# The values of the second cross-attention, made during expert routing and kept in memory

### What is the reference?

```python
# first layer, last part: 8 experts, the 2 best for each token
probs = jax.nn.softmax(h @ wg, axis=-1)
topv, topi = jax.lax.top_k(probs, K)
...
y = jnp.einsum('ebsf,efd->ebsd', h1, w2) + bb2[:, None, None, :]
moe = jnp.einsum('ebsd,bse->bsd', y, w)
return layernorm(h + moe, g2, b2)

# second layer, first part: two attentions over the context, one set of values
kv1 = (key @ kv1_w.T).reshape(B, Nk, 2, H, HD).transpose(2, 0, 3, 1, 4)
k1, v1 = (kv1[0], kv1[1])
kv2 = (key @ kv2_w.T).reshape(B, Nk, 2, H, HD).transpose(2, 0, 3, 1, 4)
k2 = kv2[0]
attn1 = jax.nn.softmax(jnp.einsum('bhqd,bhkd->bhqk', q1, k1) * SCALE, axis=-1)
attn2 = jax.nn.softmax(jnp.einsum('bhqd,bhkd->bhqk', q2, k2) * SCALE, axis=-1)
diff_attn = attn1 - lambda_full * attn2
x = jnp.einsum('bhqk,bhkd->bhqd', diff_attn, v1)
```

### What was edited?

The values of all 16 batches of the second cross-attention are now made during routing, by plain float32 matmuls (4 of 256 columns for a batch) from the context and the unsplit weights. One batch goes before the rank matmuls, one behind them, and 14 behind the small matmuls that follow; TensorE then waits until all are drained before the first block. The scalar engine drains each batch into one of two staging tiles, the sync queue stores it to memory, and loads the context of the batch four further on. In the second cross-attention the values' 12 matmuls and their drain are gone, as are the split of the value weights on GpSimd; the values of a batch are loaded from memory into one of two tiles, with a wait on the value product two batches back. Some semaphores are merged to make room (the two first constant loads share one; two of the self-attention's are replaced by VectorE's own chain).

```diff
 def kv_first(maps):
-    return [(b, m) for b in range(2) for m in range(maps)] + [(b, "v") for b in range(maps)]
+    return [(b, m) for b in range(2) for m in range(maps)] + ([(0, "v")] if maps == 1 else [])
...
     b, n = divmod(j, 2 * C)
-    item = {1: (b + 1, 0), 2: (b + 1, 1), 3: (b, "v")}.get(n)
+    item = {1: (b + 1, 0), 2: (b + 1, 1)}.get(n)
...
+        vx = at("vx", 16, [P, VT, C, SK])
+        v_made = at("v_made", 28, [P, 2, 2, D])
...
+            def load_value_context(b):
+                sp.dma_start(vx[:, b % VT], a["ctxT"][b].rearrange("p (c n) -> p c n", c=C)).then_inc(s_vx[b % VT], 16)
+            def load_values(b):
+                if b < 2:
+                    for n in range(2):
+                        sp.wait_ge(s_vmove[n], B // 2 * 16)
+                else:
+                    sp.wait_ge(st["l1x"]["pv_done"], C * (b - 1))
+                sp.dma_start(vs[:, b % 2].rearrange("p h d -> p (h d)"), v_parts[b]).then_inc(s_vmove[b % 2], 16)
...
+            for b in range(B):
+                sp.wait_ge(s_vmade, b + 1)
+                sp.dma_start(v_parts[b], v_made[:, b % 2].rearrange("p h d -> p (h d)")).then_inc(s_vmove[b % 2], 16)
+                if b + VT < B:
+                    load_value_context(b + VT)
             sp.wait_ge(s_scat, 16 * TOP * TILES)
             load_tokens(0)
...
+            def project_values(batches):
+                for b in batches:
+                    pe.wait_ge(s_vx[b % VT], (b // VT + 1) * 16)
+                    bank = ringA.to_fill(pe)
+                    for part in range(2):
+                        for c in range(C):
+                            i = pe.matmul(ps[:, bank, part * D:(part + 1) * D], vx[:, b % VT, c, part * P:(part + 1) * P],
+                                          W["l1x"][:, 3, c, :], start=(c == 0), stop=(c == C - 1))
+                    i.then_inc(s_fa, 1)
+            wait_weights("l1x")
+            project_values(range(0, V_AT[0]))
             pe.wait_ge(s_sel, 1)
...
+            project_values(range(V_AT[0], V_AT[1]))
             pe.wait_ge(s_gw, 1)
...
+            project_values(range(V_AT[1], B))
             pe.wait_ge(s_dd, ringD.fills)
+            pe.wait_ge(s_da, ringA.fills)
...
+            def drain_early_values(batches):
+                for b in batches:
+                    bank = ringA.to_drain(act)
+                    wge(act, s_vmove[b % 2], b // 2 * 16)
+                    act.activation(v_made[:, b % 2].rearrange("p h d -> p (h d)"), ps[:, bank, :], ACT.Copy).then_inc(s_da, 1)
+                    act.wait_ge(s_da, ringA.drains)
+                    act.sem_inc(s_vmade, 1)
...
             for q in range(1, 3):
                 for n in range(CH):
+                    drain_early_values(range(V_AT[1] + 2 * q - 2 + n, V_AT[1] + 2 * q - 1 + n))
                     round_weights(0, q, n)
+            drain_early_values(range(V_AT[1] + 4, B))
...
                 def values(u):
                     spread_inverse(s, u)
                     pe.wait_ge(s["pt_drained"], 2 * u + 2)
-                    pe.wait_ge(s["kv_drained"], order[u // C, "v"] + 1)
+                    pe.wait_ge(s_vmove[u // C % 2], (B // 2 + u // C // 2 + 1) * 16)
                     weigh_values(s, u)
```

More of the change, by code:

```diff
@@ L93 @@
 CT = 3
+VT = 4
+V_AT = (1, 2)
 def half_tiles(h):
@@ L132, in kv_order @@
             order += kv_half(j)
-    assert len(order) == B * (maps + 1)
+    assert len(order) == B * 2
     return {item: n for n, item in enumerate(order)}
@@ L268, in build @@
         ident = k("ident")
-        s_in = {n: sem("in_" + n) for n in ("x", "con", "vec", "rows_mask", "router")}
+        s_in = {n: sem("in_" + n) for n in ("x", "con_vec", "rows_mask", "router")}
         s_w = [sem(f"weights_in_{i}") for i in range(2)]
@@ L297, in build @@
                 "pv_done", "o_drained", "kv_drained", "ri_ready") + (() if n == "l0x" else ("p_ready",))
-                + (("kv_filled", "even_ready", "sums_ready", "r_copied", "o_scaled", "w_split") if n in ("l0x", "l1x") else ("km_ready", "max_ready", "sum_ready", "proj_filled", "proj_drained"))
+                + (("kv_filled", "even_ready", "sums_ready", "r_copied", "o_scaled", "w_split") if n in ("l0x", "l1x") else ("km_ready", "proj_filled", "proj_drained"))
                 + {"l0x": ("ctx0", "ctx1", "ctx_rounded", "ctx_split", "pt_drained2"), "l0a": ("raw_drained", "swapped_k", "swapped_q"), "l1x": ("factor_ready",)}.get(n, ())}
         s_cst = [sem(f"context_parts_moved_{i}") for i in range(CT)]
+        s_vx = [sem(f"context_in_{i}") for i in range(VT)]
+        s_vmade = sem("early_values_in_sbuf")
+        s_vmove = [sem(f"early_values_moved_{i}") for i in range(2)]
         s_qb = sem("query_biases_scaled")
@@ L390, in build @@
         ctx_parts = nc.dram_tensor("ctx_parts", (B, 2, P, C * SK), F32, kind="Internal").ap()
+        v_parts = nc.dram_tensor("v_parts", (B, P, 2 * D), F32, kind="Internal").ap()
         dk = sb("dk", [P, 8])
@@ L424, in _ @@
         def _(sp):
-            sp.dma_start(con[:], a["con"]).then_inc(s_in["con"], 16)
+            sp.dma_start(con[:], a["con"]).then_inc(s_in["con_vec"], 16)
             sp.dma_start(X[:], a["x"].rearrange("b s d -> (b s) d").rearrange("(t p) d -> p t d", p=P)).then_inc(s_in["x"], 16)
             sp.dma_start(W["l0x"][:, 0:4], a["w_l0x"].rearrange("p (w c d) -> p w c d", w=4, c=C)).then_inc(s_w[0], 16)
-            sp.dma_start(vec[:], a["vec"]).then_inc(s_in["vec"], 16)
+            sp.dma_start(vec[:], a["vec"]).then_inc(s_in["con_vec"], 16)
             sp.dma_start(maskb[:], a["mask"]).then_inc(s_in["rows_mask"], 16)
@@ L447, in load_split @@
                 else:
-                    sp.wait_ge(st["l1x"]["kv_filled"], kv_order(2)[b - CT, "v"] + 1)
+                    sp.wait_ge(st["l1x"]["kv_filled"], kv_order(2)[b - CT, 1] + 1)
                 for n, part in enumerate((ctx_hi, ctx_lo)):
@@ L501, in _ @@
             sp.dma_start(W["l1x"][:, 0:6], a["w_l1x"].rearrange("p (w c d) -> p w c d", w=6, c=C)).then_inc(s_w[1], 16)
+            sp.wait_ge(s_zero, 16)
+            for b in range(VT):
+                load_value_context(b)
             sp.wait_ge(s_w_free, 3)
             sp.dma_start(W["l1a"][:, 0], a["w_l1a"].rearrange("p (c d) -> p c d", c=C)).then_inc(s_w[0], 16)
+            for b in range(B):
[3 more added lines that the diff above has]
+                    load_value_context(b + VT)
             sp.wait_ge(s_scat, 16 * TOP * TILES)
@@ L515, in _ @@
                 load_split(b)
+            for b in range(2):
+                load_values(b)
             sp.wait_ge(st["l1x"]["qk_ready"], 8)
             sp.dma_start(w_raw[:].rearrange("p q c n -> p (q c n)"), a["w_in"]).then_inc(s_tree_w, 16)
-            for b in range(CT, B):
-                load_split(b)
-            sp.wait_ge(st["l1x"]["kv_filled"], B * 3)
+            for b in range(2, B):
+                if b + 1 < B:
+                    load_split(b + 1)
+                load_values(b)
+            sp.wait_ge(st["l1x"]["kv_filled"], B * 2)
             sp.dma_start(wout, a["w_out"]).then_inc(s_tree_w, 16)
@@ L605, in project_kv @@
                     m.then_inc(s["kv_filled"], 1)
-                pe.wait_ge(s["w_split"], 2 * (maps + 1))
+                pe.wait_ge(s["w_split"], 4)
                 for b, item in kv_first(maps):
@@ L792, in wait_weights @@
                 pe.wait_ge(s_w[WSLOT[n][0]], WSLOT[n][1])
-            pe.wait_ge(s_in["con"], 16)
+            pe.wait_ge(s_in["con_vec"], 32)
             wait_weights("l0x")
@@ L952, in _ @@
             pe.wait_ge(s_projw, 1)
-            pe.wait_ge(s["kv_drained"], 3 * B)
+            pe.wait_ge(s["kv_drained"], 2 * B)
             for pair in range(TILES // 2):
@@ L1274, in self_attention @@
                 deviation(3)
-            act.wait_ge(s_in["vec"], 16)
-            act.wait_ge(s_in["con"], 16)
+            act.wait_ge(s_in["con_vec"], 32)
+            act.wait_ge(s_in["con_vec"], 32)
             deviations(drain=False)
@@ L1335, in _ @@
                 round_weights(0, 0, n)
+            def drain_early_values(batches):
[5 more added lines that the diff above has]
+                    act.sem_inc(s_vmade, 1)
             act.wait_ge(s_router, 1)
             act.activation(router[:, 1], router[:, 0], ACT.Exp).then_inc(s_router, 1)
+            drain_early_values(range(0, V_AT[1]))
             for h in range(2):
@@ L1699, in maxes @@
                     dve.wait_ge(s["s_done"], t + 1)
-                    dve.tensor_reduce(self_max[:, t % 2, :].rearrange("p (r j) -> p r j", r=4), scores, X_AXIS, ALU.max, negate=True)\
-                       .then_inc(s["max_ready"], 1)
+                    link(dve.tensor_reduce(self_max[:, t % 2, :].rearrange("p (r j) -> p r j", r=4), scores, X_AXIS, ALU.max, negate=True))
                 def subtract_maxes(t):
-                    dve.wait_ge(s["max_ready"], t + 1)
                     wge(dve, s["pt_filled"], t - 3)
@@ L1711, in sums @@
```

(17 more changed lines are left out.)

### What did one profiled run look like?

One profiled execution on the slowest core, in us unless ns is written; L12 is line 12 of the kernel. 1 busy time (PEld: TensorE's weight loads), 2 busy tenths in 40 slices (PEclk: granted clock), 3 DMA queues, 4 the chain that ended last, 5 costly groups with the idle time before them and its releaser, 6 DMA issues.

```text
span 1023.2 us, 20063 instructions
## 1 busy us (share of the span) xinstructions
PE 844.0 (82%) x7384; PEld 699.5 (68%) x7384; DVE 765.0 (75%) x1763; ACT 591.9 (58%) x1474; POOL 158.0 (15%) x226
## 2 busy tenths in 40 slices
PE   2799998867986609999999357999999988589897
PEld 2478887555555509999999224777777766478786
DVE  5278887697487726888887566788888868699995
ACT  1588886554254405777774225788888866134323
POOL 6000001022031150000003600111111100024334
PEclk9999999979899559999999866999999987979998
DMA  9122220110500034666552303011111030000001
GB/s 370 67 95 94 94 89 17 62 63 2 227 1 3 21 122 177 239 233 228 216 206 83 93 0 124 5 40 41 43 43 43 22 117 8 1 1 1 1 9 34
DMA packets 33078, 85.26 MB, mean 83 GB/s; under 512 B 5720, under 2 KB 15456, under 8 KB 28256
## 3 DMA queue, kind: packets, MB, share of 16 engines
q1 hardware_dynamic: 27376, 75.99, 20.8%
q0 software_dynamic: 1536, 4.20, 1.3%
q10 hardware_dynamic: 4080, 3.93, 1.1%
HBM read 62.61 MB, written 19.40 MB: 80 GB/s over the span
## 4 chain that ended last, share of the span: by engine, by line
PE 57%; DVE 24%; ACT 9%; issue 4%; POOL 3%; DMA 2%; SPq 0%; ACTq 0%; DVEq 0%; POOLq 0%
PE ps L581 20%; PE ps L920 8%; PE ps L613 7%; PE ps L619 5%; PE ps L560 5%; DVE big_b L2033 3%; ACT e L1207 3%; DVE big_b L2034 3%; PE ps L627 3%; DVE mx L1628 2%; DVE big_b L2024 2%; PE ps L570 2%; DVE big_b L2038 2%; POOL moe_in L2098 2%; PE ps L773 2%
## 5 line engine op out<-in xcount | busy, mean ns | idle before, releaser
L1207 ACT ACTIVATE e<-ps,mx 128x256 f32<-128x256 f32 x256 | 119.8, 483 | 37.8 <-DVE mx L1628 37.7
L613 PE MATMUL ps<-kts,QM 32*128 32x256 f32 x768 | 95.4, 420 | 11.5 <-ACT e L1207 5.1
L1628 DVE TENSOR_REDUCE mx<-ps 128x4 f32<-128x1024 f32 x64 | 78.3, 1224 | 27.2 <-PE ps L613 26.4
L613 PEld LDWEIGHTS ps<-kts,QM 32*128 32x128 f32 x768 | 57.8, 194 | 32.6 <-issue 18.1
L581 PE MATMUL ps<-ctx_hi,kv_hi 128*128 128x256 f32 x192 | 60.2, 313 | 21.5 <-POOL ctx_lo L2064 17.2
L1893 DVE TENSOR_TENSOR w_lo<-big_a,w_hi 128x1024 fp32r<-128x1024 f32 x60 | 73.0, 1223 | 3.8 <-ACT w_hi L1329 3.7
L1360 ACT ACTIVATE gact<-ps,bb1s 128x256 f32<-128x256 f32 x120 | 50.5, 472 | 38.6 <-PE ps L581 22.0
L1329 ACT ACTIVATE w_hi<-big_a 128x1024 fp32r<-128x1024 f32 x60 | 63.2, 1060 | 16.2 <-PE ps L920 15.9
L581 PE MATMUL ps<-xb_hi,w_hi 128*128 128x256 f32 x240 | 69.1, 288 | 3.0 <-DVE xb_lo L1876 1.6
L581 PE MATMUL ps<-xb_lo,w_hi 128*128 128x256 f32 x240 | 67.6, 282 | 0.0
L581 PE MATMUL ps<-xb_hi,w_lo 128*128 128x256 f32 x240 | 67.6, 282 | 0.0
(11 more groups left out here) (237 smaller groups left out, 2579.5 us busy)
## 6 DMA issues: line engine op xcount, KB each, us to landing
big_a<-in_we SPq DMA_DIRECT2D x30, 1024.0 KB, 6.7
ctxs<-in_ctxT SPq DMA_DIRECT2D x16, 256.0 KB, 3.1
ctx_parts<-ctx_hi SPq DMA_DIRECT2D x16, 256.0 KB, 2.0
ctx_parts<-ctx_lo SPq DMA_DIRECT2D x16, 256.0 KB, 2.5
ctx_hi<-ctx_parts SPq DMA_DIRECT2D x16, 256.0 KB, 2.7
ctx_lo<-ctx_parts SPq DMA_DIRECT2D x16, 256.0 KB, 3.0
moe_in<-big_b SPq DMA_DIRECT2D x1, 3840.0 KB, 17.9
xs<-moe_in SPq DMA_DIRECT2D x15, 256.0 KB, 5.2
```

The costliest lines, as they stand in the source:

```text
L613: return pe.matmul(ps[:, bank, half * SK:(half + 1) * SK], QM[32 * r:32 * r + 32, mp, g, b * 2 * S:(b + 1) * 2 * S], kts[32 * r:32 * r + 3 ...
L1207: i = act.activation((e1, e2)[mp][:, u % 4, r * SK:(r + 1) * SK], ps[:, r, mp * SK:(mp + 1) * SK], ACT.Exp, bias=mx[:, u % 4, n:n + 1], ac ...
L1628: dve.tensor_reduce(mx[:, u % 4, 4 * hp:4 * hp + 4], ps[:, 2 * hp:2 * hp + 2, :].rearrange("p r (m n) -> p (r m) n", m=2), X_AXIS, ALU.max ...
```

### What were the times without the change?

| | |
|---|---|
| median of 3 runs | 1029.02 us (1021.23 to 1029.24) |
| profiled execution | 1025.01 us, span 1023.2 us |
| TensorE matmul | 844.0 us, 82% of the span |
| VectorE | 765.0 us, 75% |
| ScalarE | 591.9 us, 58% |
| GpSimd | 158.0 us, 15% |
| HBM read, written | 62.61 MB, 19.40 MB |

### Did it help?

The edit cost 2.4% of the run time.

The kernel after the change took 1050.43 us (median of 4 runs, 1046.78 to 1057.23) against 1027.35 us for the kernel before (4 runs): a ratio of 1.0243, 95% interval 1.0166 to 1.032. The profiled execution took 1046.78 us, its span is 1045.0 us, 21.8 us longer than that of before. It is the shortest of the four executions; the two longest (1057.23 and 1053.91 us) have the lowest mean granted clock, 0.892 and 0.894 against 0.902 and 0.900.

A forecast was written before the change was run, and what follows sets the result against it. TensorE and the scalar engine were taken to share the second cross-attention's chain, and staging-tile stores to pace routing. Minus 11 us there, plus 8 for late blocks, minus 1 for clock, about minus 4: 1025 us, range 1014 to 1036.

The forecast's parts named there:

- 8, less 1, less 11: Whole kernel: blocks 8 us late, 1 us back from a higher TensorE clock, 11 us gained in second cross-attention; about minus 4 us.
- The clock in the second cross-attention was taken as it stood: Second cross-attention: about 11 us gained in all, with no term for a change of TensorE's clock there.
- The values' matmuls run beside the chain, the scalar engine's drain lies on it: Second cross-attention: 12 value matmuls run beside the score-to-value-product part, so removing them gives less than their busy time.
- the drain's removal was sized at 0.7 us, and up to 1.3 us: Second cross-attention: 0.7 us gained for most of 14 batches, up to about 1.3 us in four rounding tree weights.
- The hole of 0.70 us: Second cross-attention: gap between the two exponential pairs, 676.84 to 677.54, said to fit the scalar engine's drain of the values.
- Routing: two staging tiles pace the early values: Routing: drain, landing and issuing take nearly 3.3 us for two batches, about 1.8 us each with reloads; blocks 8 us late.
- a batch of values was priced at 0.9 us of TensorE: Routing: four matmuls of 256 columns, from 16 of 512 taking 7.13 us; nearly twice that at clock 0.50.
- A higher clock at the start of the blocks gives back 1 to 3 us: Start of the blocks: a higher granted TensorE clock may give back 1 to 3 us; counted as 1 us.
- The way to the other side: Stores, reloads and token scatter crowd DMA queues: batch 2.5 us, blocks 18 us late, near 1036 us; over 1% slower 0.18.

### Why was the prediction wrong?

The forecast was 1025 us with a range of 1014 to 1036, from a gain of 11 us in the second cross-attention and a loss of about 7 us around routing. Measured were 1050.43 us. The main cause: without the value projections TensorE waits 1.35 us in each batch of the second cross-attention, its granted clock falls from 1.00 to 0.50 (2.4 to 1.2 GHz) at some of these waits, and a stage in which TensorE is busy for most of the time then runs slowly for several microseconds. With 12 useless matmuls put back in the values' place, and all else of the change kept, the clock stayed at 1.00 and the kernel took 1033.11 us.

In the profiled executions the sum came out as 10.3 us for the late blocks, less 2.0 us until the second cross-attention was under way, less 3.9 us for its shorter batches, plus 17.7 us for the clock there, less 0.3 us in the rest: 21.8 us, where the forecast had 8, less 1, less 11.

- *The clock in the second cross-attention was taken as it stood.* This step failed, and it is the one that turned the sum. The forecast priced what other engines wait for and put TensorE's clock there at no cost. In the profiled run four of 13 batches held a fall of the clock; against the batches of their kind that kept it they lost 6.1, 2.5, 6.1 and 3.1 us (18.63 and 18.64 us against 12.55, 15.65 against 13.19 and 12.55), 17.7 us together. That stretch became 13.8 us longer in place of 11 us shorter. The cause is shown from both sides: useless matmuls end it, and the old kernel with ten of its twelve value matmuls taken away, with no loads and no work moved, lost 2.0% by the same falls. Why one wait brings a fall and the next does not stays open, and so does whether the wait itself or the missing work of a batch brings it.

- *The values' matmuls run beside the chain, the scalar engine's drain lies on it.* This was right: with ten of the twelve matmuls taken out of the old kernel and the drain kept, a batch at the full clock stayed at 13.01 us. *But the drain's removal was sized at 0.7 us, and up to 1.3 us in the four batches that round tree weights.* Measured were 0.47 us (13.02 to 12.55) and 0.11 us (13.30 to 13.19), 3.9 us in all over the 13 batches. The hole of 0.70 us in the scalar engine's chain was not all drain. Its two pieces in the trace before are the last read of the exponentials' sums and the drain:

```profile
676.86 0.20 ACT e L1207
677.06 0.49 ACT vs L1134
```

With the drain gone, another engine's order took over: the transposes wait for VectorE's weighted difference, and that stands behind the maximum of the score group just made. This is also the wait at which the clock falls. The trace before showed both the size and the wait: one of its batches (648.10 to 660.65 us) has no value projection, takes 12.55 us and holds this wait of 1.35 us, with the clock at 1.00. The same wait stands once more near the end of the stage, where no keys are left to project, and there the clock fell to 0.50 (transposes at 828.02 us, 0.91 us in place of 0.66). The forecast read neither.

- *Routing: two staging tiles pace the early values, 1.8 us a batch, and the blocks start 8 us late.* The mechanism was right and the size nearly so: from the third batch's drain to the last (361.38 to 386.90 us) it is 1.96 us a batch, and the blocks start 10.3 us late. As the profiled run after entered routing 1.5 us earlier than the one before (the last matmuls with the gate weights start at 336.80 and 338.27 us), routing itself grew by 11.8 us. The stores landed in 3.1 us, not 2.0, and the context loads in 4.2 us, while the DMA engines were 0.95 busy with stores, reloads and the token scatter. The chain of waits runs through drain and store from 363.55 to 380.26 us, and then through the last context load (4.20 us), which its place in the queue puts behind a store, and the last batch's matmuls (2.01 us). One term was misread: a batch of values was priced at 0.9 us of TensorE, because the trace's count of 16 float32 matmuls was read as 16 of the source; each of these is two instructions, and a batch takes 1.92 us. So TensorE had almost no slack beside the stores: it was idle for 1.4 us between 366 and 387 us, and faster stores could hardly have given more than that (an estimate from this idle time). With the early values made, drained and stored, but the second cross-attention projecting its own as before, the kernel took 1035.43 us, about 10 us more than the kernel before.

- *A higher clock at the start of the blocks gives back 1 to 3 us.* The forecast gave no working for this term. The blocks did not start at a higher clock: TensorE waited 3.92 us for the tokens after the last value, and the first 5 us (391.0 to 396.2 us) ran at 0.50. But before the change that stretch was longer, from 380.47 to about 388 us (0.51 at 386 to 388, 1.00 at 388 to 390). By the first block's second products the blocks were 9.4 us late (391.04 and 400.43 us), so 0.9 us came back there, about what the sum had. In all 2.0 us came back before the second cross-attention was under way; the cause of the rest was not traced.

- *The way to the other side* was sought in the DMA queues, at 1036 us. The loss beyond that came from TensorE's clock, which no rival of the forecast named.

### What carries over to other kernels?

In a loop that TensorE nearly fills (here 12.68 of 13.02 us), work taken off TensorE is no gain by itself: look for the wait that will stand in its place, and price a fall of the clock there, since what follows at half clock is on the path (here 18.6 us for a batch in place of 12.55). Before moving work off an engine, find out what of it ends a wait (here the drain of 0.49 us on the chain, not the 1.6 us of matmuls), and read the engine that comes next in the chain in its own order. Look in the trace before for a pass of the loop that already lacks the work: here one batch did and showed the gain to be had (0.47 us), and the end of the stage, short of other work, showed the fall of the clock. Work moved into another stage's idle time delays that stage as soon as something that everyone waits for, here the token load, stands behind it in a queue.

### What did the runs show of the hardware?

In the kernel after, TensorE waits 1.35 us once in each batch of the second cross-attention, and is busy for 11.20 of a batch's 12.55 us. At four of these waits, in 13 batches, the granted clock fell from 1.00 to 0.50 (2.4 to 1.2 GHz); in the batch from 668.92 to 687.55 us it was back at 1.00 by the next fourth score group, some 14 us after the wait. The kernel before has two waits of the same length: at the one that ends at 652.16 us the clock stayed at 1.00, at the one that ends at 828.02 us it fell to 0.50. The Trainium skill, "TensorE: Matmul & The Clock Gate", section "A second HAM failure mode: psum-queue depth-cycling", tells of a kernel in which TensorE idles so briefly and so often between groups of matmuls that its clock swings between the two levels, and throughput is lost in the swings; the trace agrees, with stretches of 40 us of this stage at mean clocks of 0.83 to 0.91. Matmuls whose result nobody reads kept the clock up: 12 of them a batch, 1.62 us, were worth about 16 us (ratios of 1.0085 and 1.0243 to the kernel before).
